# A recommendation tower on one core: another order of the units, fewer batch units, transposes nearer to their use

**Profiler page.** How to read it: one execution, slowest core, us unless ns; L and a number is a source line. 1 busy time by engine, 2 the same in 40 slices (tenths; PEclk the granted TensorE clock), 3 DMA queues, 4 the chain that set the end, 5 groups by cost and what they waited for, 6 DMA issues and landing times.

```text
span 452.7 us, 9545 instructions
## 1 busy us (share of the span) xinstructions
PE 396.2 (88%) x2912; PEld 222.8 (49%) x2912; DVE 347.8 (77%) x381; ACT 323.2 (71%) x2594; POOL 242.5 (54%) x260
## 2 busy tenths in 40 slices
PE   0224799999979999999989999999969999999957
PEld 0113344545545564655545555555545556555536
DVE  1123599999985798799987789799969789899901
ACT  1000479987993799667994799658986798768961
POOL 5777777777777777777777777777400000000000
PEclk9999899999998999999989999999999999999988
DMA  5776981111111111111111111111000000000000
GB/s 124 166 162 155 225 221 29 28 26 28 28 27 28 30 27 28 27 28 29 28 30 29 28 27 29 26 28 29 18 1 3 0 2 2 1 2 1 1 1 0
DMA packets 13635, 19.28 MB, mean 43 GB/s; under 512 B 5584, under 2 KB 6928, under 8 KB 13584
## 3 DMA queue, kind: packets, MB, share of 16 engines
q1 hardware_dynamic: 5392, 10.27, 9.5%
q0 software_dynamic: 8192, 8.40, 8.3%
HBM read 18.65 MB, written 0.00 MB: 41 GB/s over the span
## 4 chain that ended last, share of the span: by engine, by line
PE 57%; ACT 21%; DVE 7%; POOL 7%; issue 6%; DMA 2%; DVEq 0%
ACT rows_prod L367 20%; PE bil L554 20%; PE bil L539 13%; PE z_ps L574 11%; POOL gathered L347 7%; PE side_ps L599 5%; DVE rows_prod L440 2%; PE side_ps L604 2%; DVE prod L449 2%; PE bil L522 1%; DMA gathered<-in_tbl,ids_sb 1%; PE z_ps L589 1%; PE bil L635 1%; PE bil L659 1%; DVE prod L456 1%
## 5 line engine op out<-in xcount | busy, mean ns | idle before, releaser
L367 ACT ACTIVATE rows_prod<-rows_prod 128x64 f32<-128x64 f32 x1280 | 305.9, 242 | 99.3 <-DVE rows_prod L440 99.0
L347 POOL DMA_INDIRECT gathered<-in_tbl,ids_sb x256 | 242.3, 947 | 80.4 <-issue 77.5
L367 ACT ACTIVATION_READ_ACCUMULATOR rows_prod<-rows_prod 128x1 f32 x1280 | 240.9, 188 | 0.0
L554 PE MATMUL bil<-emb,k_sb 64*128 64x256 f32 x1280 | 172.3, 398 | 8.7 <-DVE emb L428 6.9
L449 DVE TENSOR_TENSOR prod<-bil,emb 128x1024 f32<-128x1024 f32 x128 | 153.9, 1215 | 17.7 <-PE bil L554 17.5
L554 PEld LDWEIGHTS bil<-emb,k_sb 64*128 64x128 f32 x1280 | 121.7, 194 | 81.0 <-issue 42.1
L440 DVE TENSOR_TENSOR rows_prod<-bil,gathered 128x1024 f32<-128x1024 f32 x96 | 116.3, 1215 | 18.6 <-PE bil L539 18.6
L539 PE MATMUL bil<-k_sb,emb 64*128 64x512 f32 x384 | 102.8, 617 | 0.9 <-DVE rows_prod L440 0.8
L574 PE MATMUL z_ps<-prod,sel_sb 128*32 128x512 f32 x576 | 85.2, 605 | 0.0
L539 PEld LDWEIGHTS bil<-k_sb,emb 64*128 64x128 f32 x384 | 33.1, 186 | 32.5 <-issue 14.1
L428 DVE COPY emb<-bil 128x512 f32<-128x512 f32 x32 | 21.8, 680 | 34.3 <-PE bil L522 34.3
(11 more groups left out here) (31 smaller groups left out, 83.7 us busy)
## 6 DMA issues: line engine op xcount, KB each, us to landing
k_sb<-in_k_blocks SPq DMA_DIRECT2D x24, 256.0 KB, 4.9
gathered<-in_tbl,ids_sb POOLq DMA_INDIRECT x256, 2.4
k_sb<-in_k_blocks SPq DMA_DIRECT2D x8, 192.0 KB, 6.1
inner<-in_dense_rows SPq DMA_DIRECT2D x64, 1.0 KB
w_sb<-in_w SPq DMA_DIRECT2D x1, 1024.0 KB
k_sb<-in_k_blocks SPq DMA_DIRECT2D x8, 64.0 KB, 4.6
w_sb<-in_w SPq DMA_DIRECT2D x1, 512.0 KB
ids_sb<-in_ids SPq DMA_DIRECT2D x1, 128.0 KB, 2.1
```

Of the source, the lines that this page charges most:

```text
L347: pool.indirect_dma_start(gathered[:, q % 2, t, field * EMBED:(field + 1) * EMBED], None, tables[field], bass.IndirectOffsetOnAxis(ap=ids_ ...
L367: last = act.activation(row, row, ACT.Copy, accum_out=z_rows[:, t, half, col:col + 1])
L554: last = pe.matmul(out[:, s, i * CHUNK:(i + 1) * CHUNK], k_sb[rows, n, :], e[rows, j, :], start=True, stop=True)
```

**Starting point.**

| | before |
|---|---|
| median of 3 runs | 456.8 us (454.54 to 457.21) |
| profiled execution: time, span | 454.52 us, 452.7 us |
| TensorE (PE) busy | 396.2 us (88%) |
| VectorE (DVE) busy | 347.8 us (77%) |
| ScalarE (ACT) busy | 323.2 us (71%) |
| GpSimd (POOL) busy | 242.5 us (54%) |

**Reference program.**

```python
e = jnp.stack([tbl_0[ids[:, 0]], ..., tbl_31[ids[:, 31]]], axis=1)      # 1024 x 32 x 64
p, q = e[:, ROW_IDX], e[:, COL_IDX]                                     # the 496 pairs i < j
z = jnp.einsum('bne,hne,bnh->bn', p, kernel, q)
h = jnp.concatenate([z, dense_ctx], axis=1)                             # 1024 x 512
h = jnp.maximum(h @ W_top1 + b_top1, 0.0)                               # 512
h = jnp.maximum(h @ W_top2 + b_top2, 0.0)                               # 256
y = h @ W_top3
```

**Change tried.** The order of the units within each quad is written out as a string ("b" a batch unit, "f" a fields unit, after the quad's inner unit) instead of being spread evenly. A chunk has 22 batch units instead of 24 and 34 fields units instead of 32; the last seven units of the chunk are fields units. VectorE sums the rows of two batch units per chunk instead of four. A quad is transposed two units before its inner unit instead of four (not before the second unit of the quad ahead, as in the kernel before). Two of the four head pieces are put at other units.

```diff
-BATCH_PAIRS = [0, 0, 1, 2, 2, 2, 2, 3]
+ORDER = ["", "ff", "bfbf", "bbffbb", "bbffbffb", "fbffffbfbb", "fffbfbfbfffb", "fbbfbfbfffffff"]
...
-        couples = [(x, m) for x in range(0, k - 1, 2) for m in range(2)][:BATCH_PAIRS[k]]
+        couples = [(x, m) for x in range(0, k - 1, 2) for m in range(2)][:ORDER[k].count("b") // CT]
         firsts = [own[1 + m * k + x] for x, m in couples]
-        batch = [("batch", n, t) for n in firsts for t in range(CT)]
-        fields = [("fields", n, 0) for n in own[1:] if n not in firsts and n - 1 not in firsts]
-
-        count = len(batch) + len(fields)
-        places = [x * count // len(batch) for x in range(len(batch))]
-        units += [batch.pop(0) if x in places else fields.pop(0) for x in range(count)]
+        batch = iter([("batch", n, t) for n in firsts for t in range(CT)])
+        fields = iter([("fields", n, 0) for n in own[1:] if n not in firsts and n - 1 not in firsts])
+        units += [next(batch) if x == "b" else next(fields) for x in ORDER[k]]
...
-SUM_UNITS = [10, 20, 30, 40]
+SUM_UNITS = [28, 39]
...
-    return max(first - 4, q * NU + FIRST_OF[k - 1] + 1) if k else max(first - 4, 0)
+    return max(first - 2, q * NU + FIRST_OF[k - 1] + 1) if k else max(first - 2, 0)
...
-PIECE_UNITS = [10, 20, 30, 40]
+PIECE_UNITS = [14, 20, 30, 39]
```

**After the run.** New time over old: 0.954, so faster.

The changed kernel takes 434.5 us (four runs, 434.35 to 434.77) against 455.7 us for the kernel before (four runs, one more than above); the ratio is 0.954, 95% interval 0.950 to 0.958.

The account below looks back on a forecast made before the run. VectorE and TensorE were taken to bound the first chunk, TensorE the later ones until it stops for ScalarE's sums. Terms -8.2 - 2 - 2.5 - 2.5 + 4 = -11 us, from 456.8 to about 446 us, range 439 to 454.

Parts of the forecast that it names:

- slow clock: Reduced TensorE clock after the stops at the chunks' ends: about 2 us expected to be won back.
- VectorE's dropped sums: Two fewer VectorE row sums per chunk, 1.24 us each, counting only in the first chunk: 2.5 us won.
- The turn's wait of 8.2 us: TensorE's waiting for ScalarE's row sums at the four turns, 8.2 us: nearly all would go.
- The copy of the second quad at each boundary: Wait at each chunk's start, 6.1 us, would stay because the quad's transpose cannot move ahead of that boundary.
- Two units less of lead: Transposing two units ahead instead of four lets two more units run before an early gather: about 2.5 us from the start.
- The added reductions: Two more fields units per chunk fill one more pair for the selector reduction: 1.00 us of TensorE, 4 us over four chunks.
- The start: Ahead of the first turn: 2.5 us from later transposes and 2.5 us from VectorE's sums, less 1 us of reductions.
- The way to slower: Bunched batch units overrun four row buffers; VectorE waits 3.82 us about once more per chunk, holding TensorE: about 463 us; slower 0.07.

**Why the prediction was wrong in size.**

The main cause of the 21 us is the one that the prediction named: the sums of the batch rows on ScalarE no longer end after TensorE has come to the turn, the point where it must wait for them. The step that failed is the price of the stops at the chunks' ends. The slow clock that goes with them was put at 2 us and measured 6.2 us, and a second wait at the same boundaries, that for VectorE's copy of a transposed quad, was expected to stay and gave back 2.7 us.

The profiled executions, whose spans differ by 19.8 us, can be added up by place. From one turn to the next TensorE's idle time is the waits at the chunk's end to within 0.1 us, so what is left of a difference there is busy time.

| us | forecast | measured |
|---|---|---|
| waits before the four turns | -8.2 | -8.2 |
| slow clock | -2 | -6.2 |
| waits for the copy of a chunk's second quad | 0 | -2.7 |
| ahead of the first turn, without its share of these waits | -4 | -4.5 |
| TensorE's added work in the three later chunks | +3 | +1.8 |
| sum | -11.2 | -19.8 |

The waits before the turns were 1.90, 0.32, 1.89 and 4.11 us, those for the copy 2.02 us at each of three boundaries, now 1.14 us. The slow clock is 3.2 us of busy time in the second chunk (98.91 us against 95.70 us for the same work in the third) and 3.0 us in the tail (12.22 against 9.24 us). The added work is what the busy time of a later chunk grew by: from 95.70 to 96.36 us, and in the last chunk from 95.50 to 96.00 us. The 4 us forecast ahead of the first turn are 2.5 us for the later transposes and 2.5 us for VectorE's dropped sums, less 1 us of reductions.

Two runs bear out the cause. With the last four batch units put at the chunk's end in the changed kernel, the time went from 434.5 back to 455.4 us; with ScalarE then summing one row in 16 of these units it fell to 440.1 us. So 15.3 of the 20.9 us that the place of these units is worth come from ScalarE's lateness. There, too, the price was paid twice: 7.4 us of waits before the turns went, and 7.5 us of TensorE's busy time with the same work. The other 5.6 us remained with ScalarE relieved, and there the copy of the next quad was waited for 2.55 us at a boundary instead of 1.14 us.

Point by point:

- The turn's wait of 8.2 us would go: right. No TensorE wait for row sums is left in the changed kernel; ScalarE now waits for the turns instead, 15.4 us in all.
- About 2 us of slow clock would come back: too small, by two to three times. Before, the granted clock fell to 0.50 (the 1.2 GHz level) after TensorE had been busy for only 0.91 of 4 us ahead of the last turn. The layers behind that turn took 15.7 us; they take 12.7 us at a clock of 1.00. That is 3.0 us for the last stop alone. Of the 3.2 us in the second chunk, at a clock of 0.97, an estimated 1.6 us ran while ScalarE was awaited anyway, since the wait before the turn at its end was 0.32 us and those of the first and third chunk were 1.90 and 1.89 us. How much slow clock there is differs between executions: 19 of the kernel before took 451.5 to 458.0 us at mean granted clocks of 0.972 to 0.985. The stop at the last turn, in the kernel before:

```profile
432.00:436.00 4.00, 0.91 (x8) 0.00 (x1) 0.00 (x0) 4.00 (x35) 0.00 (x0) 1.00 0.00 0
436.00:440.00 4.00, 2.28 (x33) 1.81 (x34) 0.00 (x0) 1.57 (x10) 0.00 (x0) 0.66 0.02 4
440.00:444.00 4.00, 4.00 (x11) 3.08 (x10) 0.48 (x1) 0.48 (x1) 0.00 (x0) 0.50 0.00 0
```

  (Window, length, busy us of PE, PEld, DVE, ACT and POOL, then the granted clock.) The Trainium skill, "TensorE: Matmul & The Clock Gate", Part 1, says that the array idles at half rate and that activity releases the throttle; at this stop the trace agrees, with 0.50 from 440 to 444 us and 0.99 in the 4 us behind, in which TensorE stayed busy.
- The copy of the second quad at each boundary, 6.1 us, would stay since its transpose cannot move: wrong. It fell to 3.4 us (2.0 to 1.1 us a boundary), with the new order alone as well, and rose to 7.7 us with the last four batch units at the chunk's end. VectorE was the late one there, not the transpose: before the second boundary it worked without a gap from 222 us until the copy began at 231.88 us. A batch unit costs TensorE about 0.9 us and VectorE 1.2 us, while a fields unit brings TensorE half of a 1.0 us reduction on top, 1.4 us in all. So seven fields units ahead of the boundary let VectorE catch up, and batch units there leave it behind.
- VectorE's dropped sums would count in the first chunk alone, 2.5 us: wrong in kind. With four sums a chunk again the changed kernel took 439.1 us, 4.6 us more, 1.1 us in every chunk. VectorE's mean share of 87% in a chunk of the kernel before (86.51 of 99.6 us) had hidden that it is nearly full in some stretches: 19.17 and 19.60 of 20 us in 180 to 220 us of the changed kernel, which has fewer of these sums.
- Two units less of lead would give 2.5 us at the start and nothing else: the largest miss among the parts. With the transposes four ahead again the changed kernel took 445.5 us, 11 us more; in the profiled executions it was 9.8 us, 5.1 us of them by the first turn. Of that 3.8 us lie at the start: VectorE's second operation on the inner unit of the fourth quad began at 56.42 us there and at 52.65 us in the changed kernel. The rest came in all chunks; near the end of the third the chain had moved to VectorE for 7 us. That an early transpose holds a pair of PSUM banks, so that an ordinary unit has to wait for the copy, is how the code reads; no run took it apart from the place of the copy among VectorE's work.
- The added reductions would cost 4 us: too much. There are 32 more of their matmuls, at 1.00 us for eight, but TensorE's busy time in a later chunk grew by only 0.5 to 0.7 us; why it grew by less than 1 us stays open.
- The start, 4 us with the first chunk's reductions taken off, came out at 4.5 us, in part by luck. Taken back one at a time in the changed kernel, the lead was worth 5.1 us by the first turn and the two sums 1.1 us; with the new order alone the first turn began at 136.8 us (136.5 us before), so the waits that went there won nothing until the transposes and VectorE's sums were changed as well.
- The way to slower, batch units that overrun the four row buffers, did not come about: no wait of VectorE for a ScalarE sum stands in the waits view of the changed kernel. Its price was also off: 456.8 us with four sums of 3.82 us and 4 us of reductions, and nothing gained, is 476 us and not 463 us.

These prices do not add up to the gain (20.9, 11 and 4.6 us for three parts, 21 us in all): each was measured with the others in place. The new order alone, with the transposes, the VectorE sums and the head pieces as before, won 8.7 us; the rest won 11.2 us on top of it, 7.6 us of that before the first turn. Relieving ScalarE in the kernel before by giving VectorE two of the chunk's last sums won only 3.7 us, since the wait at the boundary passed to VectorE (3.15 us). The table says where the time went, not which part brought it. Behind the mis-sized stops, the second thing that failed was to price each part by itself on the old path and to take TensorE for the only limit behind it in the later chunks. Of the two moved head pieces none was run by itself; they are in the 11.2 us.

**What to carry to other kernels.**

Where engines meet only at the end of a stage, look at how long the slowest of them still works after its last input has come, and put the inputs it needs first; its mean busy share (71% here) says nothing of that. Before pricing a change by the wait that it removes, look for the engine that would be next in line at that point: here VectorE held TensorE for another 1 to 3 us at each boundary, and two parts priced at 2.5 us each, fewer sums on VectorE and later transposes, were worth 4.6 and 11 us once ScalarE was out of the way. A stop of TensorE is paid twice where the clock falls: 11 us of waits at the chunks' ends went, and 6.2 us of slow clock with them, of which the tail's 3.0 us were nothing else.

**What the runs showed of the hardware that was not expected.**

The slow clock did not follow every stop, not even within one execution. In the kernel before, the first and the third boundary had the same two waits (2.02 us, then 1.90 and 1.89 us). Around the first of these turns (136.5 us) the granted clock fell to 0.61, around the third (337.4 us) it stayed at 1.00:

```profile
136.00:140.00 4.00, 3.46 (x42) 2.73 (x44) 0.00 (x0) 1.08 (x6) 3.09 (x4) 0.61 0.14 31
...
336.00:340.00 4.00, 2.59 (x46) 2.26 (x48) 1.10 (x2) 1.95 (x13) 0.00 (x0) 1.00 0.00 0
```

Likewise, in the changed kernel with its last four batch units put at the chunk's end, a wait of 2.56 us for the copy at the second boundary was followed by a granted clock of 0.63 over 4 us; with ScalarE then summing one row in 16 of these units the same wait, 2.55 us, was followed by a clock of 1.00. What decides this stays open. The spread of the times goes with it: ten runs of the kernel before with two of its VectorE sums moved to the chunk's end lay between 449.4 us (mean granted clock 0.985) and 455.5 us (0.970), while the four runs of the changed kernel, at 0.999 to 1.000, lay within 0.42 us.

TensorE's busy time seems to include matmuls that are held up: in the changed kernel with the transposes put back to four units ahead it was busy 97.2 us in a chunk, in the changed kernel itself 96.4 us, with the same work at the same clock of 1.00. The Trainium skill, "Perfetto Trace Analysis", section "Identifying the Most-Contended Engine", calls matmul busy share no good measure of how close a kernel is to its roofline, because pipelined instructions look smaller in the trace. No run here tests that reason; these two figures show busy time that is longer for the same work.
